# Reordering the TensorE queue of a fused adaLN attention layer, and merging the two Wo units into one

### Which function is being tuned?

```python
h = _layernorm(x, axis=-1) * (1 + ca) + sa
# attention
q = (x @ Wq).reshape(b, n, HEADS, DIM_HEAD).transpose(0, 2, 1, 3)
kv = (x @ Wkv).reshape(b, n, 2 * KV_HEADS, DIM_HEAD)
...
q = q * cos + _rotate_half(q) * sin
k = k * cos + _rotate_half(k) * sin
...
dots = jnp.einsum('bhid,bhjd->bhij', q, k) * SCALE
attn = jax.nn.softmax(dots, axis=-1)
out = jnp.einsum('bhij,bhjd->bhid', attn, v)
out = out.transpose(0, 2, 1, 3).reshape(b, n, HEADS * DIM_HEAD)
return out @ Wo + bo
...
x = x + ga * _L0_attn_ref(h, ...)
h = _layernorm(x, axis=-1) * (1 + cb) + sb
x = x + gb * _L0_ffn_ref(h, ...)
```

### What does the change do?

All eight slots are written anew. Parts of `qt` and `kt` that stood two to four in a row now mostly stand one by one, with `m`, `s`, `S` or `qkv` between them; `S0`, `S1`, `s` and `m` move inside their slots too, and slot 0 and slot 4 no longer have `S0` near their first place. The two units `yT0` and `yT1`, of 16 fp32 products with 128 columns in all, become one unit of 8 fp32 products with 256 columns, in four parts of two products; each part waits only for the quarter of `o_t` that it reads.

```diff
--- before.py
+++ after.py
@@ -58,14 +58,14 @@
 
 
 SLOTS = [
-    "s4 S0 s5 s6 m S1 m s7 mul0 xT0 xT0 mul1 m m m m",
-    "S0 qt4 qt4 qt4 mT1 m qt4 qkv02 qkv12 m qt5 S1 qt5 qt5 qt5 m m m s8 m",
-    "S0 recip1 S1 m s9 qt6 qt6 qt6 qt6 m m s10 s11 m qkv00 qkv10 m mT2 m",
-    "S0 s12 s13 S1 kt0 kt0 m qt7 mul2 qt7 qt7 qt7 m m mul3 m kt0 m kt0 m",
-    "S0 m s14 m kt1 m s15 kt1 S1 kt1 m kt1 m m yT0 mT3",
-    "stats S0 yT1 m qt0 qt0 m m qkv01 qt0 qt0 S1 m qt1 m qt1 zT0 zT0 qt1 qt1 recip0 m",
-    "S0 rstd m s0 S1 s1 s2 m s3 m m qkv11 qt2 qt2 qt2 qt2 m mT0 m",
-    "qt3 S0 S1 m m m m m qt3 qt3 norm qt3 m",
+    "m m s4 s5 S0 m s6 s7 mul0 xT0 xT0 S1 m m qt4 mul1 m qt4",
+    "mT1 S0 qt4 m qt4 qkv02 S1 s8 qt5 m qkv12 m qt5 m qt5 m qt5 m",
+    "recip1 m s9 m S0 qt6 s10 m qt6 s11 S1 qt6 m qt6 qkv00 m qkv10 mT2 m",
+    "S0 s12 S1 kt0 m qt7 m m qt7 s13 m mul2 m qt7 mul3 qt7 m",
+    "m kt0 kt0 m m kt0 m s14 kt1 S0 kt1 s15 S1 m yT0 kt1 yT0 kt1 yT0 mT3 m",
+    "S0 yT0 qkv01 S1 qt0 qt0 m qt0 m qt0 zT0 m stats qt1 m qt1 m qt1 m zT0 qt1 s0 recip0",
+    "m s1 S0 rstd s2 qt2 S1 qt2 s3 qt2 m qt2 qkv11 m mT0 m m m",
+    "S0 qt3 S1 qt3 m m qt3 m m qt3 m norm m",
 ]
 
 
@@ -100,7 +100,7 @@
 
 LATE_UNITS = ([("qt", s) for s in range(4, PAIRS)] + [("s", h) for h in range(4, HEADS)] + [("mT", q) for q in range(1, 4)])
 
-OUT_UNITS = [("yT", 0), ("yT", 1), ("zT", 0)]
+OUT_UNITS = [("yT", 0), ("zT", 0)]
 QKV_ORDER = [(0, 2), (1, 2), (0, 0), (1, 0), (0, 1), (1, 1)]
 
 
@@ -108,12 +108,6 @@
 
     banks, turn = [], 0
     for _, u in ALL_UNITS:
-        if u == ("yT", 1):
-            banks.append(first_half)
-            assert turn - first_turn < 4
-            continue
-        if u == ("yT", 0):
-            first_half, first_turn = turn % 4, turn
         banks.append(turn % 4)
         turn += 1
     return banks
@@ -124,7 +118,7 @@
 TAIL_SLOTS, TAIL_RECIPROCALS_AT = 10, 3
 EARLY_MLP_AT = {5: -2, 6: -1}
 TAIL_PRODUCTS_AT = 6
-TAIL_AT = {("yT", 0): 7, ("yT", 1): 8, ("zT", 0): 9}
+TAIL_AT = {("yT", 0): 7, ("zT", 0): 9}
 
 
 SIGNS_AT, SECOND_GATE_AT = 2, 4
@@ -583,7 +577,7 @@
 
             def unit(st, place, u):
                 kind, ps, par = u[0], (tail_ps if st.tail else unit_ps)[bank(st, place)], st.par(ahead(u))
-                if kind in ("s", "zT") or (kind == "qkv" and u[2] != 2) or u == ("yT", 0):
+                if kind in ("s", "zT") or (kind == "qkv" and u[2] != 2):
                     return
                 act.wait_ge(unit_full, nth_unit(st, place))
                 if kind == "xT":
@@ -928,11 +922,11 @@
             def unit(st, place, u, part, last):
                 kind, ps, par = u[0], (tail_ps if st.tail else unit_ps)[bank(st, place)], st.par(ahead(u))
                 before = last_in_bank(st, place)
-                if st.tail and u == ("yT", 0):
+                if st.tail and u == ("yT", 0) and part == 0:
                     pe.wait_ge(probs_ready, 2 * B * PAIRS)
-                if st.tail and u == ("zT", 0):
+                if st.tail and u == ("zT", 0) and part == 0:
                     pe.wait_ge(o_un_ready, B * PAIRS)
-                if before and u != ("yT", 1) and part == 0:
+                if before and part == 0:
                     wait_for_reader(st, *before)
                 if kind == "xT":
                     if part == 0:
@@ -979,10 +973,10 @@
                     pe.wait_ge(max_ready, st.count(16, 4 * (u[1] + 1), ahead(u)))
                     ins = pe.transpose(ps[:, 0:P], neg_max[u[1]], ident[:, :])
                 if kind == "yT":
-                    pe.wait_ge(o_t_ready, st.count(4, 0))
-                    own = slice(u[1] * P, (u[1] + 1) * P)
-                    for s in range(PAIRS):
-                        ins = pe.matmul(ps[:, own], wo_sb[:, s, :], o_t[:, s, own],
+                    each = PAIRS // PARTS["yT"]
+                    pe.wait_ge(o_t_ready, st.count(4, (part * each) // 2 + 1, -1))
+                    for s in range(part * each, part * each + each):
+                        ins = pe.matmul(ps[:, 0:N], wo_sb[:, s, :], o_t[:, s, :],
                                         start=s == 0, stop=s == PAIRS - 1)
                 if kind == "zT":
                     if part == 0:
```

### What did one profiled run look like?

How to read it: one execution, slowest core, us unless ns; L and a number is a source line. 1 busy time by engine, 2 the same in 40 slices (tenths; PEclk the granted TensorE clock), 3 DMA queues, 4 the chain that set the end, 5 groups by cost and what they waited for, 6 DMA issues and landing times.

```text
span 681.7 us, 13018 instructions
## 1 busy us (share of the span) xinstructions
PE 646.1 (95%) x3605; PEld 507.0 (74%) x3605; DVE 455.1 (67%) x937; ACT 547.4 (80%) x1147; POOL 441.1 (65%) x397
## 2 busy tenths in 40 slices
PE   4598999999999999999999999999999999988997
PEld 3476777777778777877777777878787877765986
DVE  6475767577676767676767668676777676656762
ACT  3479898788787888889888888788888888768786
POOL 1558676869687676767676868677676767643210
PEclk9999999999999999999999999999999999999999
DMA  8112323333333323323333333332333332331211
GB/s 236 41 33 48 79 64 73 71 79 78 78 78 75 78 67 78 75 50 71 76 69 66 78 78 78 78 78 63 78 78 66 73 69 64 86 72 49 78 32 46
DMA packets 35162, 49.63 MB, mean 73 GB/s; under 512 B 14128, under 2 KB 24384, under 8 KB 35136
## 3 DMA queue, kind: packets, MB, share of 16 engines
q1 hardware_dynamic: 35136, 49.31, 31.5%
HBM read 21.24 MB, written 2.36 MB: 35 GB/s over the span
## 4 chain that ended last, share of the span: by engine, by line
PE 84%; ACT 4%; DMA 4%; DVE 3%; issue 3%; POOL 1%; SPq 1%; DVEq 0%; ACTq 0%; POOLq 0%
PE o_ps L1033 14%; PE o_ps L1023 10%; PE score_ps L1004 9%; PE unit_ps L985 8%; PE unit_ps L976 8%; PE score_ps L1006 8%; PE unit_ps L965 7%; PE o_ps L1089 4%; PE unit_ps L950 3%; PE unit_ps L952 3%; PE unit_ps L951 3%; DMA o_t<-recip_rows 2%; DMA recip_rows<-recip 1%; PE unit_ps L980 1%; PE unit_ps L1067 1%
## 5 line engine op out<-in xcount | busy, mean ns | idle before, releaser
L529 POOL TENSOR_TENSOR rot_sum<-rot_a,rot_b 128x512 f32<-128x512 f32 (+1 forms) x96 | 105.0, 1100 | 165.8 <-DVE rot_b L785 165.7
L543 POOL TENSOR_TENSOR probs_lo<-probs,probs_hi 128x512 fp32r<-128x512 f32 x160 | 202.4, 1285 | 14.7 <-ACT probs_hi L681 14.7
L793 DVE TENSOR_REDUCE w_all<-unit_ps 128x2 f32<-128x512 f32 x256 | 167.4, 685 | 55.9 <-PE unit_ps L976 53.1
L678 ACT ACTIVATE probs<-score_ps 128x512 f32<-128x512 f32 x256 | 149.8, 594 | 11.0 <-PE score_ps L1006 9.7
L965 PEld LDWEIGHTS unit_ps<-ident_r,qk_rot 128*128 128x128 f32 x640 | 108.8, 195 | 49.8 <-issue 32.0
L965 PE MATMUL unit_ps<-ident_r,qk_rot 128*128 128x128 f32 x640 | 134.2, 295 | 8.1 <-ACT k_lo L607 5.9
L533 POOL TENSOR_TENSOR qk_rot<-rot_sum,qk_rot 128x512 fp32r<-128x512 f32 (+1 forms) x96 | 117.5, 1237 | 1.5 <-ACT qk_rot L628 1.5
L1004 PE MATMUL score_ps<-q_hilo,k_hi 128*128 128x512 f32 x256 | 107.3, 419 | 8.3 <-issue 7.0
L610 ACT ACTIVATE q_hilo<-unit_ps 128x512 fp32r<-128x512 f32 x128 | 77.0, 601 | 41.2 <-PE unit_ps L965 40.6
L976 PEld LDWEIGHTS unit_ps<-k_hi,q_hilo 128*128 128x128 f32 x512 | 87.5, 192 | 25.7 <-issue 8.5
L783 DVE TENSOR_TENSOR rot_a<-unit_ps,cos_sb 128x512 f32<-128x512 f32 (+1 forms) x96 | 57.4, 597 | 67.5 <-PE unit_ps L952 66.6
(11 more groups left out here) (107 smaller groups left out, 1010.3 us busy)
## 6 DMA issues: line engine op xcount, KB each, us to landing
q_him_all<-q_hilo SPq DMA_DIRECT2D x64, 256.0 KB
o_t<-recip_rows SPq DMA_DIRECT2D x64, 256.0 KB, 3.8
o_un<-o_un SPq DMA_DIRECT2D x32, 256.0 KB, 2.9
out_x<-w_all SPq DMA_DIRECT2D x16, 128.0 KB, 1.8
xa<-in_L_attn_x SPq DMA_DIRECT2D x3, 640.0 KB, 7.2
q_him_all<-neg_max_t SPq DMA_DIRECT2D x64, 4.0 KB
w_all<-in_L_attn_Wq SPq DMA_DIRECT2D x1, 512.0 KB, 5.4
w_sb<-in_L_ffn_w SPq DMA_DIRECT2D x2, 256.0 KB, 3.3
```

The costliest lines, as they stand in the source:

```text
L529: pool.tensor_tensor(total, rot_a[k % 2][:, 0:heads, :], rot_b[k % 2][:, 0:heads, :], ALU.add).then_inc(rot_summed, 1)
L543: pool.tensor_tensor(probs_lo[s % 2][:, jc, :, :], probs[s % 2][:, jc, :, :], probs_hi[s % 2][:, jc, :, :].bitcast(F32), ALU.subtract).the ...
L678: ins = act.activation(probs[s % 2][:, jc, :, :].rearrange("p h i -> p (h i)"), score_ps[jc][:, :], ACT.Exp, scale=SCALE)
L793: dve.tensor_reduce(neg_max[u[1] // 4][:, first:first + C], ps[:, :].rearrange("p (c j) -> p c j", c=C), AX.X, ALU.max, negate=True).then_ ...
```

### How fast was the old version?

| what | value |
|---|---|
| time, median of 3 runs (lowest to highest) | 684.88 us (683.85 to 686.24) |
| the profiled execution: span | 681.7 us |
| TensorE (PE) busy | 646.1 us, 95% |
| PE weight loads (PEld) busy | 507.0 us, 74% |
| ScalarE (ACT) busy | 547.4 us, 80% |
| VectorE (DVE) busy | 455.1 us, 67% |
| GpSimd (POOL) busy | 441.1 us, 65% |
| from 300 to 400 us: PE, PEld, DVE, ACT, POOL busy | 98.86, 77.74, 70.07, 83.17, 75.57 us |
| mean granted TensorE clock | 0.999 |

### What was expected?

The prediction took TensorE's own queue as the bound where the change acts. Savings of about 5 + 1 + 5.5 = 11.5 us, less 2 us for new waits, gave 675.5 us, range 668 to 685.

### Faster or slower?

The kernel now needs 2.3% more time.

The changed kernel took 699.68 us (median; 698.14 to 707.20), against 684.37 us for the kernel before on the same chip: a ratio of 1.0227 (95% interval 1.0193 to 1.0261). That is 15.3 us slower, where about 9 us faster was forecast.

A forecast was written before the change was run, and what follows sets the result against it.

The forecast's parts named there:

- Transposing products put one by one: TensorE's slots: places where no m follows such a product fall from about 29 to 22 a batch, saving about 5 us.
- Two Wo units merged: Wo on TensorE: sixteen 256-column instructions take 3.4 to 3.8 us against 3.4 to 3.6 for both units; 0 to 2 us saved.
- The wait of the scores S0 in slot 4: TensorE's 7.0 us wait, taken for the maxima's transfer, mostly goes as 1.5 us of products precede S0; 4 to 7 us.
- New waits: On TensorE, 2 us taken back because banks are held longer and m follows S1 more closely in slot 1.
- the strongest way to be wrong: PE waits 0.9 us a batch for a bank's reader or the exponentials, ScalarE being busy; costs 13 us, ends at 687.

### Why was the prediction wrong?

The cause of the slowdown: the merged Wo unit got a PSUM bank whose last reader is VectorE's row-maximum reduction of s14 (the scores of one head), and that reduction stands in VectorE's queue behind two products, mul2 and mul3, that wait for the softmax reciprocals to come back through DRAM (VectorE stood 1.45 us ahead of them in the step shown). TensorE stood still ahead of Wo for 22.3 us in 15 steps. With nothing altered but the bank, the kernel took 669.38 us (ratio to the kernel before 0.9764, 0.9737 to 0.9790) instead of 699.68 us (1.0227).

**Transposing products put one by one, forecast 5 us saved: right in direction, and rather more than forecast.** The forecast charged 0.05 us to each place where something other than an `m` follows, which is 0.11 us less 0.06. The trace before has both: of the row of four the first takes 0.06 us and each of the other three 0.11 us (starts at 302.23, 302.29, 302.40 and 302.51, then the `m` at 302.62). One alone ahead of S0 takes 0.06 us as well (311.83 to 311.89), but the first instruction of S0 behind it then takes 0.28 us (311.89 to 312.17), against 0.23 us behind another product (301.30 to 301.53), while an `m` behind a single one takes 0.23 us (311.36 to 311.59). In the changed kernel it is so for a projection too: 0.28 us behind a single transposing product (311.98 to 312.26), 0.23 us behind an `m` (312.96 to 313.19). So the 0.05 us is there, and the forecast could count its places by what follows; whether the loading of weights is the reason, no run shows: the profile's records of the loads of these products, 0.195 us on average, are longer than either distance. At full clock a step of the changed kernel spends 35.8 us outside waits, against 36.3 us before: 0.5 us a step, near 7 us over 13 steps, for the new order and the merge together, and the merge alone gave 0.06 us a step. With the bank put right it was 35.7 us. How much of it is the transposing products and how much other moves of the new order no run separates.

**Two Wo units merged, forecast 0 to 2 us saved: right in size, but it carried the loss.** Put alone into the old order, the merge changed the time outside waits from 36.32 to 36.26 us a step, under 1 us in all, and made the kernel slower: ratio 1.0096 (1.0072 to 1.0119).

**The wait of the scores S0 in slot 4, forecast 4 to 7 us saved: right in size.** It fell from 7.0 us in 15 times to 1.6 us in 2, and with the merge alone in the old order it stayed, at 8.5 us. That it is a wait for the transfer of the maxima was an inference; no run took that transfer by itself.

**New waits, charged with 2 us: this is the step that failed.** They came to 22.3 us ahead of Wo, and in three steps a fall of the clock behind them. The forecast named a wait for the reader of a bank as the strongest way to be wrong, priced it at 0.9 us a step and gave it to ScalarE; it did not ask who reads the bank that each unit now gets. The diff tells it: `yT0` stood before mT3, the last of the transposed maxima, in the order of endings, and the merged unit ends behind it. Banks go by that order, so Wo moves from the bank of kt0, read by ScalarE, to the bank of s14, read by VectorE. In the profile before, VectorE's row is mul2 and mul3 from 310.28 to 313.41 us and s14's reduction behind them, and Wo started at 313.46 us: the kernel before had no slack there, and Wo simply did not depend on the reduction. With the merge alone in the old order this dependence added 0.5 us a step.

**The new order made it three times that, from both sides.** In the changed kernel the wait is 1.5 us a step. Measured from the gathering of the sums, s14's reduction ends 16.2 us later, where it was 15.6 us with the merge alone in the old order; and TensorE is done with what stands ahead of Wo after 14.7 us, where it was 15.2 us. So about half of the added 1.0 us is a gain of the new order that TensorE then waits away. The other half is late reciprocals: their write is issued 5.1 us behind the gathering, where it was 4.1 us, and 0.6 of this 1.0 us reaches the reduction. Of the 1.0 us, 0.7 us is VectorE, which makes them later, and 0.3 us is a queue that the forecast did not look at: SyncE's transfers start one behind the other in the program's order, and the write of the reciprocals (311.17 us) stands behind a copy (309.91 us) that waits for qt5, which the new order spreads to the end of slot 1. That queue already held the reciprocals back by 0.7 us in the kernel before, and 1.0 us in the changed one, so more could be won there than had been lost. With those transfers started ahead of the copy, and the bank left as it was, the waits ahead of Wo fell from 22.3 to 4.0 us and the kernel took 673.39 us, ratio 0.9807 (0.9782 to 0.9832). Either remedy is enough to make the change a gain, since Wo waits only if its bank hangs on the reduction and the reduction is late.

**The granted clock added to it.** In three of 13 steps the wait of 1.5 to 2.1 us was followed by a granted clock of 0.50, for about 3 us. Those steps spent 37.4 to 37.6 us outside waits, 1.6 to 1.8 us over the others, 5.0 us in all. In the middle steps of the kernel before, and of the other four (the merge alone, another bank, sooner transfers, and both of these), no such stretch was found. That the wait brought the fall is thus likely, and not shown: ten steps with a wait of 1.5 to 1.6 us kept the full clock. What sets the changed kernel apart from those five is that it waits about 1.5 us in every one of the middle steps.

**The sum.** Over the 13 steps of the middle: waits went from 5.2 to 21.0 us (+15.8), half clock +5.0, the rest 13 x -0.53 = -6.9, together +13.9 us; the steps measure 13 x (37.78 - 36.73) = +13.7 us. The other 1.6 us of the 15.3 lies behind them, where the changed kernel has one more stretch at half clock (639 to 642 us). The forecast had the gains of this sum and not its first two terms. With the wait taken away, by the other bank, the kernel is at 0.9764 of before, which is 668.2 us on the chip of the result: 7 us better than the 675.5 us forecast, so the gains were sized too small.

### What carries over to other kernels?

When a change alters the order in which buffers are dealt, write out for each unit who read its buffer last and what that reader has in front of it in its own queue: here the bank of s14 came free at about 322.2 us, behind two products, the first of which VectorE could start only at 318.89 us. TensorE, busy for 98.86 us of the 100 from 300 us on before the change, had no slack for such an edge, so look for what now runs just in time, like Wo at 313.46 us behind a product of VectorE that ended at 313.41 us. And follow each product that is moved later to the queue it feeds: here finished reciprocals stood 1.0 us behind a transfer that waited for something else, and starting them first took 1.2 us from the wait of each step.

### What was not expected of the hardware?

Waits of only 1.5 to 2.1 us were followed by the half clock in three of 13 steps, while ten steps with a wait of 1.5 to 1.6 us kept 1.00. In two of the three TensorE had been busy without a gap up to the wait; in the third it had stood for 0.49 us shortly before. What tells the three from the ten was not found. In the kernel with the merge alone one step had a wait of 1.51 us and kept the full clock, while ahead of the middle steps, at 61 to 64 us, the clock was at half behind a wait of 1.27 us; the kernel before has the same 1.27 us there and kept 1.00. The 707.20 us run of the changed kernel had a mean granted clock of 0.984, against 0.990 to 0.993 in the other three, so its 7 to 9 us over them may come in part from how often this happens; no trace shows where its clock fell.
